# Adding the causal mask of the row-maximum scores on TensorE instead of VectorE

## The chip, the cores and the metric

The kernel runs on the 8 cores of one Trainium2 chip, every core with its own share of the work and no exchange between them. The metric is the device time in microseconds (us) of the slowest core, as the median of several executions.

## The reference

For x of 4 batches x 512 tokens x 256 channels a modulation vector gives six rows of 256 values (sa, ca, ga, sb, cb, gb). Then:

```
h = layernorm(x) * (1 + ca) + sa
x = x + ga * attention1(h)          # 16 heads of 16, causal, softmax(q k / sqrt(16)) v, projection
h = layernorm(x) * (1 + cb) + sb
x = x + gb * (h + silu(rms(h) @ W_in' + mod * (rms(h) @ A) @ B) * (rms(h) @ W_up') @ W_down')
      # mod = 0.1 * tanh(attention2(rms(h)) @ A), attention2 again 16 heads of 16, causal
```

Both attentions mask every key that is later than the query, and the kernel takes the row maximum of the masked scores before the exponential.

## The kernel before

**Shares.** Two cores take one batch. Each computes the whole first attention (512 queries) and its own half of the second (256 queries, 64 of each tile of 128) and of the feed-forward. The tokens are ordered so that a core's own 64 come first in each tile of 128.

**Scores twice.** Queries and keys are split into three bfloat16 parts, laid out as 96 rows (`KROWS`) in `qp` and `kp` by DMAs. An attention works out its scores twice. First, `scores_for_max` (line 907) makes them with queries on the partitions, in pieces: a *piece* is 128 queries of one head against the keys up to them, 128 to 512 columns wide, masked only in its last 128 columns. VectorE's `row_max` (line 716) reduces each piece to one column of `mcol`. When the pieces of a group (two heads in the first attention, four in the second) are done, `turn_max` (line 919) transposes `mcol` on TensorE, `max_rows` (line 725) splits the negated maxima in two bfloat16 rows `mrow`, and SyncE's `maxima` (line 408) sends them by DMA into rows 96 and 97 of the queries. Second, `scores_for_probs` (line 942) makes the scores again, transposed (keys on the partitions), with these two rows subtracting the maximum and an identity matmul of `future` adding the mask (lines 950 and 953); ScalarE takes the exponential (line 593), and `products` (line 956, matmuls at line 969) multiplies by the values.

**The items.** `Attention.max_steps` has five items of scores for each group, in the widths 512, 512, 384+128, 384+128 and 256+256: 8 pieces, 2560 columns. The first attention has 8 groups (64 pieces), the second 4 (32 pieces). In the first a piece is one matmul with 128 queries as weights (96*128). In the second it is two matmuls (96*64), one for each of two heads, the one to PSUM partitions 0 to 63, the other to 64 to 127 (line 915 in both). The items and the transposes (`turn`) share three PSUM banks `MAX`; item i waits until VectorE has read item i-3.

**The order on TensorE** is written out. A ramp of 16 items in the first attention (15 in the second) comes ahead of the first `scores_for_probs`, which waits for the maxima's DMA; in the first attention's ramp a filling matmul (`keep_warm`, line 904) follows each item, in the second's feed-forward matmuls (line 886) come between. From then on `attention` (line 973) issues one or two items, then one step of `scores_for_probs`, then `products` of a finished batch. VectorE does its items in the same order, and four times in each attention `quotients` (line 736), which divides the products by their sums.

**The fused operation.** `row_max` (line 721) is one `tensor_tensor_reduce` for each piece: it reads the piece in PSUM and the mask in SBUF (`past_all`, or `past_own` in the second attention: 512 columns, zeros but for the last 128), adds, writes the sum back to PSUM and takes the maximum. In the trace each is a CUSTOM_DVE_ANT_0 with a DVE_READ_ACCUMULATOR2_ANT behind it. GpSimd makes the two masks at the start (lines 474, 475, 497, 498).

Of the kernel before, what the change touches and what calls it, by code (L numbers as in the profile page):

```python
# [6 lines left out]
BF16 = mybir.dt.bfloat16  # L7
F32R = mybir.dt.float32r
ALU = mybir.AluOpType
ACT = mybir.ActivationFunctionType  # L10

# [2 lines left out]
BATCHES, T, C = 4, 512, 256  # L16
P = 128
# [15 lines left out]
KROWS = TERMS * HD  # L33
MROWS = 2
SCALE = HD ** -0.5
NEG = -3.0e38
# [114 lines left out]
def build(nc, x, c_t, masks, wcols, wrows, wqk1_t, wv1_t, wproj_t, ln, wqk2_t, wv2_t, wo, a_mat, b_mat, win_t, wup_t,  # L151
          wdown_t, out):
    with ExitStack() as ctx:
        def sb(name, shape, dt=F32):
            return ctx.enter_context(nc.sbuf_tensor(name, shape, dt))
# [47 lines left out]
        ident = sb("ident", [P, P])  # L203
        ident_bf = sb("ident_bf", [P, P], BF16)
        mask_sb = sb("mask_sb", [P, 3, P])
        past_all = sb("past_all", [P, T], BF16)
        past_own = sb("past_own", [P, T], BF16)
        future = sb("future", [P, P], BF16)
        ones_bf = sb("ones_bf", [P, P], BF16)
        minus_half = sb("minus_half", [P, TT])  # L210
# [41 lines left out]
        kp = sb("kp", [P, H, T], BF16)  # L252
        vaug = sb("vaug", [P, TT, H, 2 * HD])
        probs = sb("probs", [P, RING, T])
        mcol = sb("mcol", [P, 2, HC])
# [16 lines left out]
        def quarters(ap):  # L272
            return ap.rearrange("p (g c) -> p g c", g=4)[:, :, 0:R]

        def queries(A):
            return qp if A.whole else qp_own
# [5 lines left out]
        def half_of(n):  # L282
            return slice(n * T // 2, (n + 1) * T // 2)
# [6 lines left out]
        MAX, PV = (bank[0], bank[1], bank[7]), (bank[5], bank[6])  # L290
# [173 lines left out]
        def _(pool):  # L464
# [5 lines left out]
            for eye in (ident, ident_bf):  # L470
                ins = pool.affine_select(out=eye[:, :], in_=eye[:, :], compare_op=ALU.not_equal, fill=1.0, base=0,
                                         pattern=[[1, P]], channel_multiplier=-1)
            ins.then_inc(consts_made, 1)
            pool.memset(past_all[:, :], 0.0)
            pool.memset(past_own[:, :], 0.0)
            pool.memset(a_whole[:, :, :], 0.0)
            pool.memset(b_raw[:, :], 0.0).then_inc(zeroed, 1)

# [15 lines left out]

            pool.wait_ge(masks_landed, 16)
            pool.wait_ge(zeroed, 2)
            pool.tensor_copy(past_all[:, T - P:T], mask_sb[:, 0, :])
            pool.tensor_copy(past_own[:, T - P:T], mask_sb[:, 1, :])
            pool.tensor_copy(future[:, :], mask_sb[:, 2, :]).then_inc(masks_made, 1)
            scatters(first)  # L500

# [19 lines left out]
            for k in range(KC):  # L521
                ins = pool.tensor_copy(quarters(a_whole[:, k, :]), a_raw[:, k, :].unsqueeze(1).to_broadcast([P, 4, R]))
# [8 lines left out]
            for n, g in enumerate((1, 3)):  # L531
                rows = slice(g * BLK, (g + 1) * BLK)
# [29 lines left out]
            for p in range(FC // 2 - 1):  # L562

                pool.wait_ge(act_hi_ready, p + 1)
                at = slice(2 * p, 2 * p + 2)
# [3 lines left out]
        def _(act):  # L569
# [12 lines left out]
            def attention(A, between):  # L582
                for n in range(len(A.prob_steps)):
# [8 lines left out]
                    act.wait_ge(A.st_full, n + 1)  # L592
                    act.activation(probs[:, n % RING, :], bank[2 + n % 3][:, :], ACT.Exp, scale=SCALE).then_inc(A.exp_done, 1)  # L593
                    between(n)

            act.wait_ge(c_landed, 16)
            act.activation(c_th[:, :, :], c_sb[:, :, :], ACT.Tanh, scale=0.5).then_inc(c_tanh_ready, 1)
            act.wait_ge(wqk1_landed, 16)
# [6 lines left out]
            for dst, ready in ((h_t[:, 0, :, :], h_hi_ready), (h_whole, h_whole_ready)):  # L605
                for k in range(KC):
                    act.wait_ge(t1_full, k + 1)
                    act.activation(dst[:, k, :], T1[k][:, :], ACT.Identity, scale=sa_ca[:, KC + k:KC + k + 1],
                                   bias=sa_ca[:, k:k + 1]).then_inc(ready, 1)
# [5 lines left out]
            act.copy(mod_row[:, SB], MAX[1][:, 0:C])  # L615
            act.activation(mod_row[:, CB], MAX[1][:, C:2 * C], ACT.Identity, bias=1.0).then_inc(rows_read, 1)

# [17 lines left out]
            def between(n):  # L635
                n = EARLY_PIECES + (n - PIECE_START) // 2 if n >= PIECE_START and (n - PIECE_START) % 2 == 0 else len(pieces)
                if n < len(pieces):
                    round_piece(n)
# [8 lines left out]
            for t in range(TT):  # L647
                act.wait_ge(xh_ready, t + 1)
                ins = act.activation(xn[:, t, :], xh[:, t, :], ACT.Square, scale=C ** -0.5, accum_out=ss[:, t:t + 1])
                if t % 2:  # L650
# [3 lines left out]
            for n in range(2):  # L654
                act.wait_ge(t2_full, n + 1)
                for k in range(KC):
                    act.activation(h_t[:, 0, k, half_of(n)], T2[n][k][:, 0:T // 2], ACT.Identity,  # L657
                                   scale=ln_w[:, 0, k:k + 1]).then_inc(h2_hi_ready, 1)
# [44 lines left out]
        def _(dve):  # L703
# [10 lines left out]
                                      ALU.subtract).then_inc(A.lo_ready, 1)  # L714

            def row_max(A, i, m):
                past, g = (past_all, past_own)[not A.whole], m // (A.group_end[0] + 1)
                dve.wait_ge(A.max_full, i + 1)
                for _, width, at, place in A.max_steps[m]:
                    seen = MAX[i % 3][:, at:at + width]  # L720
                    ins = dve.tensor_tensor_reduce(seen, seen, past[:, T - width:T], 1.0, NEG, ALU.add, ALU.max,  # L721
                                                   mcol[:, g % 2, place:place + 1])
                ins.then_inc(A.max_read, 1)

            def max_rows(A, i, g):
# [56 lines left out]
            for t in range(TT):  # L782
                ins = dve.bn_stats(stats[:, t, :], xt[:, t, :])
            ins.then_inc(stats_ready, 1)
            dve.wait_ge(stats_ready, 1)
            for t in range(TT):
                ins = dve.bn_aggr(mv[:, t, :], stats[:, t, :])
# [22 lines left out]
            for n in range(2):  # L810
                for t in (2 * n, 2 * n + 1):
                    dve.wait_ge(proj_full, t + 1)
                    ins = dve.bn_stats(stats[:, t, :], PROJ[t][:, 0:C])
                ins.then_inc(stats2_ready, 1)
                dve.wait_ge(stats2_ready, n + 1)
                for t in (2 * n, 2 * n + 1):
                    ins = dve.bn_aggr(mv[:, t, :], stats[:, t, :])  # L817
# [44 lines left out]
            for p in range(FC // 2):  # L862
                dve.wait_ge(silu_ready, p + 1)
                at = slice(2 * p, 2 * p + 2)
# [3 lines left out]
            for p in range(FC // 2):  # L868
# [4 lines left out]
                at = slice(2 * p, 2 * p + 2)  # L873
# [7 lines left out]
        def _(pe):  # L881
# [25 lines left out]
            def scores_for_max(A, i, m):  # L907
                heads = [h for piece in A.max_steps[m] for h, _, _, _ in piece[0]]
                if heads[0] % HC == 0 or m == 0:

                    pe.wait_ge(A.scattered[heads[0] // HC], 16 * SCATTERS)
                    pe.wait_ge(A.soft_scattered[heads[0] // HC], 16 * SOFT_SCATTERS)
                for matmuls, width, at, _ in A.max_steps[m]:
                    for h, q, rows, row in matmuls:
                        mm = pe.matmul(MAX[i % 3][row:row + rows, at:at + width], queries(A)[0:KROWS, h, q:q + rows],  # L915
                                       kp[0:KROWS, h, 0:width], start=True, stop=True)
                mm.then_inc(A.max_full, 1)

            def turn_max(A, i, g):
# [22 lines left out]
            def scores_for_probs(A, n):  # L942
                g = max(h for h, _, _ in A.prob_steps[n]) // A.group_heads
                pe.wait_ge(A.max_landed[g], 16 * MROWS * (1 if A.whole else 2))
                if n >= 3:
                    pe.wait_ge(A.exp_done, n - 2)
                to = bank[2 + n % 3]
                for h, kb, at in A.prob_steps[n]:
                    q = kb * A.per_tile
                    pe.matmul(to[:, at:at + A.queries - q], kp[0:KROWS + MROWS, h, kb * P:(kb + 1) * P],  # L950
                              queries(A)[0:KROWS + MROWS, h, q:A.queries], start=True, stop=False)

                    mm = pe.matmul(to[:, at:at + A.per_tile], ident_bf[:, :], future[:, 0:A.per_tile], start=False, stop=True)  # L953
                mm.then_inc(A.st_full, 1)
# [52 lines left out]
            for m in range(2 * KC):  # L1007
                for k in range(KC):
                    mm = pe.matmul(bank[0][:, m:m + 1], wcol_sb[:, k, m * P:(m + 1) * P], c_silu[:, k, :], start=(k == 0),
                                   stop=(k == KC - 1))  # L1010
# [4 lines left out]
            for t in range(TT):  # L1015
                pe.wait_ge(xhat_ready, t + 1)
                for k in range(KC):
                    mm = pe.transpose(T1[k][:, t * P:(t + 1) * P], xh[:, t, k * P:(k + 1) * P], ident[:, :])
# [53 lines left out]
            for t in range(TT):  # L1072
                pe.wait_ge(xn_ready, t + 1)
                for k in range(KC):
                    mm = pe.transpose(T2[t // 2][k][:, t % 2 * P:(t % 2 + 1) * P], xn[:, t, k * P:(k + 1) * P], ident[:, :])
# [90 lines left out]
            for p in range(FC // 2):  # L1166
                for n in range(2):
                    f = 2 * p + n
                    mm = pe.matmul(ZB[p][:, n * TO:(n + 1) * TO], b_parts[:, f * P:(f + 1) * P], zt[:, :], start=False,
                                   stop=(n == 1))  # L1170
# [4 lines left out]
            for act_part, ready, w_parts in ((act_hi, act_hi_ready, (wdown_hi, wdown_lo)), (act_lo, act_lo_ready, (wdown_hi,))):  # L1175
                for f in range(FC):
                    pe.wait_ge(ready, f // 2 + 1)
                    for q in range(SHARE):
                        for w in w_parts:
                            last = act_part is act_lo and f == FC - 1  # L1180
                            mm = pe.matmul(DOWN[q][:, 0:C], act_part[:, f, q * P:(q + 1) * P], w[:, f, :],  # L1181
                                           start=(act_part is act_hi and w is wdown_hi and f == 0), stop=last)
# [59 lines left out]
```

## Time and profile before

| | |
|---|---|
| Time, median of 3 executions | 180.9 us (179.33 to 181.55) |
| Span of the profiled execution, slowest core | 177.1 us (the other cores: 171.3 to 177.0) |
| Time less span (median) | 3.8 us |
| PE (matmul) busy | 142.4 us, 80%, 1067 matmuls |
| PEld (weight load) busy | 90.3 us, 51% |
| DVE (VectorE) busy | 107.1 us, 60% |
| ACT (ScalarE) busy | 70.7 us, 40% |
| POOL (GpSimd) busy | 64.7 us, 37% |
| DVE at line 721: 96 fused operations, 96 accumulator reads | 29.7 + 14.7 us, 13.1 us |
| PE at line 915: 64 + 64 matmuls | 18.8 + 7.2 us |

Starts and windows are in us from the start of the span. A line of the timeline begins with start and duration, and ends, in brackets, with the engine's idle time before it and what ended it. The ends of matmuls are modelled, so their pace is read from start to start. The granted clock is a share of 2.4 GHz; 0.5 is the lower level, 1.2 GHz. The time of the profiled execution by itself is not among the three executions shown; its span lies 3.8 us under their median, and 2.2 to 4.5 us under each of them.

### The profile page before, as it was taken

To read this page: it belongs to the slowest core of one execution; us is meant where nothing else is said; L and a number is where in the kernel's file an instruction comes from. 1 tells how busy PE (TensorE), PEld (TensorE's weight loads), DVE (VectorE), ACT (ScalarE), POOL (GpSimd) and SP (SyncE) were. 2 spreads that over 40 slices of the span, in tenths; PEclk is the share of its full clock that TensorE was granted. 3 is DMA by queue.
4 is the path that set the end of the run, shared out by engine and by line. 5 is a ranking of instruction groups with operands and counts; after the bars stand their busy time and mean duration, and the time that the engine had idled before them with its cause. 6 is when DMAs were issued, how large, how long until landed. Compare 5 with 4: busy or idle time off the path is not lost.

```text
span 177.1 us, 2960 instructions; the slowest of 8 cores (171.3 to 177.1 us)
## 1 busy us (share of the span) xinstructions
PE 142.4 (80%) x1067; PEld 90.3 (51%) x1067; DVE 107.1 (60%) x333; ACT 70.7 (40%) x138; POOL 64.7 (37%) x65
## 2 busy tenths in 40 slices
PE   7685999106975993997999968993799999997963
PEld 2273588002423542533465725993677877653752
DVE  2562149104995979859731777760488755285892
ACT  2036035800003875535664076432022648833400
POOL 7112006994006959270000152279910000090640
PEclk9985599955798799589999999999699999999998
DMA  3899618999998070000000000299980000200001
GB/s 121 214 291 313 234 36 131 122 126 111 120 137 293 6 242 0 3 0 3 5 1 4 0 0 0 62 142 127 114 94 1 7 3 4 60 4 0 2 0 59
DMA packets 11697, 14.12 MB, mean 80 GB/s; under 512 B 2306, under 2 KB 9602, under 8 KB 11682
## 3 DMA queue, kind: packets, MB, share of 16 engines
q1 hardware_dynamic: 10946, 11.97, 33.5%
q0 software_dynamic: 736, 1.97, 8.8%
q8 instruction: 8, 0.13, 0.3%
q14 instruction: 7, 0.06, 0.1%
HBM read 7.82 MB, written 0.26 MB: 46 GB/s over the span
## 4 chain that ended last, share of the span: by engine, by line
PE 46%; DMA 20%; DVE 17%; SPq 7%; issue 3%; ACT 3%; POOL 1%; DVEq 0%; ACTq 0%
DMA kp<-probs 11%; PE bank L915 9%; PE bank L969 8%; PE bank L950 8%; PE bank L886 8%; DMA wrow_sb<-in_wrows 7%; SPq L394 4%; DVE bank L721 4%; DMA qp<-mrow 3%; PE bank L953 3%; DVE act_hi L865 3%; DVE quot L745 2%; PE bank L998 2%; PE bank L1181 1%; PE bank L1042 1%
## 5 line engine op out<-in xcount | busy, mean ns | idle before, releaser
L593 ACT ACTIVATE probs<-bank 128x512 f32<-128x512 f32 x60 | 33.9, 599 | 38.1 <-PE bank L953 37.9
L721 DVE CUSTOM_DVE_ANT_0 bank<-bank,past_all 128x384 f32<-128x384 f32 (+2 forms) x64 | 29.7, 512 | 16.7 <-PE bank L915 16.7
L915 PE MATMUL bank<-kp,qp 96*128 96x384 bf16 (+2 forms) x64 | 18.8, 359 | 13.4 <-DMA kp<-probs 10.0
L904 PE MATMUL bank<-ones_bf 128*128 128x512 bf16 x77 | 24.9, 434 | 3.2 <-DVE mcol L721 1.3
L721 DVE CUSTOM_DVE_ANT_0 bank<-bank,past_own 128x512 f32<-128x512 f32 (+3 forms) x32 | 14.7, 519 | 12.3 <-PE bank L915 12.3
L953 PE MATMUL bank<-future,ident_bf 128*128 128x128 bf16 (+1 forms) x128 | 20.6, 214 | 0.0
L950 PE MATMUL bank<-qp,kp 98*128 98x384 bf16 (+2 forms) x64 | 18.2, 330 | 2.8 <-DMA qp<-mrow 2.6
L915 PEld LDWEIGHTS bank<-kp,qp 96*128 96x128 bf16 x64 | 6.3, 114 | 24.2 <-issue 15.6
L969 PE MATMUL bank<-probs,vaug 128*32 128x256 f32 (+5 forms) x256 | 17.4, 387 | 0.0
L904 PEld LDWEIGHTS bank<-ones_bf 128*128 128x128 bf16 x77 | 8.1, 109 | 12.2 <-issue 3.6
L953 PEld LDWEIGHTS bank<-future,ident_bf 128*128 128x128 bf16 x128 | 12.9, 102 | 2.2 <-issue 1.2
L560 POOL TENSOR_TENSOR wdown_lo<-wdown,wdown_hi 128x2048 fp32r<-128x2048 f32 x1 | 4.5, 4531 | 25.6 <-ACT wdown_hi L691 25.6
L721 DVE DVE_READ_ACCUMULATOR2_ANT mcol<- 128x1 f32 x96 | 13.1, 136 | 0.0
L886 PE MATMUL bank<-h_t,wqk 128*128 128x512 f32 (+1 forms) x48 | 11.7, 403 | 0.2 <-ACT h_t L657 0.2
L741 DVE STREAM_TRANSPOSE ot<-bank 128x512 f32<-128x512 f32 (+1 forms) x8 | 4.6, 577 | 11.6 <-PE bank L969 11.6
L950 PEld LDWEIGHTS bank<-qp,kp 98*128 98x128 bf16 x64 | 6.8, 106 | 8.3 <-DMA qp<-mrow 3.1
L886 PEld LDWEIGHTS bank<-h_t,wqk 128*128 128x128 f32 x48 | 8.9, 205 | 3.2 <-issue 1.7
L481 POOL TENSOR_SCALAR rstd<-mv 128x2 f32<-128x2 f32 (+1 forms) x3 | 0.7, 229 | 26.3 <-DVE mv L817 22.4
L915 PE MATMUL bank<-kp,qp_own 96*64 96x512 bf16 (+3 forms) x64 | 7.2, 333 | 3.7 <-DMA kp<-probs 3.7
L969 PEld LDWEIGHTS bank<-probs,vaug 128*32 128x32 f32 x256 | 6.4, 110 | 6.4 <-issue 3.6
L708 DVE TENSOR_TENSOR probs<-bank,probs 128x512 f32<-128x512 f32 (+1 forms) x8 | 5.0, 619 | 7.5 <-ACT probs L574 7.5
L950 PE MATMUL bank<-qp_own,kp 98*128 98x256 bf16 (+3 forms) x64 | 8.8, 234 | 0.0
(143 smaller groups left out, 268.2 us busy)
## 6 DMA issues: line engine op xcount, KB each, us to landing
kp<-probs POOLq DMA_DIRECT2D x12, 128.0 KB, 8.6
kp<-probs SPq DMA_DIRECT2D x12, 128.0 KB, 10.5
qp<-probs SPq DMA_DIRECT2D x10, 128.0 KB, 11.0
wqk_whole<-in_wqk_t SPq DMA_DIRECT2D x2, 512.0 KB, 10.2
wrow_sb<-in_wrows SPq DMA_DIRECT2D x1, 1024.0 KB, 11.6
win_whole<-in_win_t SPq DMA_DIRECT2D x1, 1024.0 KB, 11.1
wup_whole<-in_wup_t SPq DMA_DIRECT2D x1, 1024.0 KB, 8.1
wdown<-in_wdown_t SPq DMA_DIRECT2D x1, 1024.0 KB, 5.7
```

The source lines that it names most:

```text
L394: eng.dma_start(dst[t * HD:(t + 1) * HD, f // 2 * HC:(f // 2 + 1) * HC, 0:width], part(f, n)[:, 0:width]).then_inc((A.scattered, A.soft_sc ...
L593: act.activation(probs[:, n % RING, :], bank[2 + n % 3][:, :], ACT.Exp, scale=SCALE).then_inc(A.exp_done, 1)
L708: dve.tensor_tensor(rest(f)[:, 0:width], banks[f][:, 0:width], part(f, 0)[:, 0:width], ALU.subtract).then_inc(A.rest_ready, 1)
L721: ins = dve.tensor_tensor_reduce(seen, seen, past[:, T - width:T], 1.0, NEG, ALU.add, ALU.max, mcol[:, g % 2, place:place + 1])
L741: dve.transpose(o.rearrange("p b c -> p (b c)"), PV[u % 2][:, 0:A.queries]).then_inc(A.pv_read, 1)
L865: dve.tensor_tensor(act_hi[:, at, :], gate[:, at, :], up[:, at, :], ALU.mult).then_inc(act_hi_ready, 1)
L886: mm = pe.matmul(to, w[:, w_part, k, cols], src(x_part, k), start=((x_part, w_part, k) == (0, 0, 0)), stop=(last and n_part == len(parts) ...
L904: pe.matmul(to[:, :], ones_bf[:, :], ones_bf[:, :].unsqueeze(1).to_broadcast([P, T // P, P]), start=True, stop=True)
L915: mm = pe.matmul(MAX[i % 3][row:row + rows, at:at + width], queries(A)[0:KROWS, h, q:q + rows], kp[0:KROWS, h, 0:width], start=True, stop= ...
L950: pe.matmul(to[:, at:at + A.queries - q], kp[0:KROWS + MROWS, h, kb * P:(kb + 1) * P], queries(A)[0:KROWS + MROWS, h, q:A.queries], start= ...
L953: mm = pe.matmul(to[:, at:at + A.per_tile], ident_bf[:, :], future[:, 0:A.per_tile], start=False, stop=True)
L969: mm = pe.matmul(PV[u % 2][row:row + 2 * HD, q:A.queries], vaug[:, kb, h, :], probs[:, n % RING, at:at + A.queries - q], start=(kb == 0), ...
```

## The change

The masks shrink to their last 128 columns. In `scores_for_max` each piece gets a third (first attention: second) matmul, which adds the mask to the piece's last 128 columns: the identity as weights, the mask's 128 columns as the moving operand, full 128 rows by 128 columns of the array. `row_max` becomes a plain maximum over PSUM, one `tensor_reduce` for a piece, and one for both pieces of an item 256+256. It writes nothing back to PSUM and reads no mask. GpSimd leaves out two memsets of the start.

```diff
--- before.py
+++ after.py
@@ -8,6 +8,7 @@
 F32R = mybir.dt.float32r
 ALU = mybir.AluOpType
 ACT = mybir.ActivationFunctionType
+AXIS = mybir.AxisListType
 
 
 
@@ -203,8 +204,8 @@
         ident = sb("ident", [P, P])
         ident_bf = sb("ident_bf", [P, P], BF16)
         mask_sb = sb("mask_sb", [P, 3, P])
-        past_all = sb("past_all", [P, T], BF16)
-        past_own = sb("past_own", [P, T], BF16)
+        past_all = sb("past_all", [P, P], BF16)
+        past_own = sb("past_own", [P, P], BF16)
         future = sb("future", [P, P], BF16)
         ones_bf = sb("ones_bf", [P, P], BF16)
         minus_half = sb("minus_half", [P, TT])
@@ -471,8 +472,6 @@
                 ins = pool.affine_select(out=eye[:, :], in_=eye[:, :], compare_op=ALU.not_equal, fill=1.0, base=0,
                                          pattern=[[1, P]], channel_multiplier=-1)
             ins.then_inc(consts_made, 1)
-            pool.memset(past_all[:, :], 0.0)
-            pool.memset(past_own[:, :], 0.0)
             pool.memset(a_whole[:, :, :], 0.0)
             pool.memset(b_raw[:, :], 0.0).then_inc(zeroed, 1)
 
@@ -494,8 +493,8 @@
 
             pool.wait_ge(masks_landed, 16)
             pool.wait_ge(zeroed, 2)
-            pool.tensor_copy(past_all[:, T - P:T], mask_sb[:, 0, :])
-            pool.tensor_copy(past_own[:, T - P:T], mask_sb[:, 1, :])
+            pool.tensor_copy(past_all[:, :], mask_sb[:, 0, :])
+            pool.tensor_copy(past_own[:, :], mask_sb[:, 1, :])
             pool.tensor_copy(future[:, :], mask_sb[:, 2, :]).then_inc(masks_made, 1)
             scatters(first)
 
@@ -714,12 +713,15 @@
                                       ALU.subtract).then_inc(A.lo_ready, 1)
 
             def row_max(A, i, m):
-                past, g = (past_all, past_own)[not A.whole], m // (A.group_end[0] + 1)
+                g, pieces = m // (A.group_end[0] + 1), A.max_steps[m]
                 dve.wait_ge(A.max_full, i + 1)
-                for _, width, at, place in A.max_steps[m]:
-                    seen = MAX[i % 3][:, at:at + width]
-                    ins = dve.tensor_tensor_reduce(seen, seen, past[:, T - width:T], 1.0, NEG, ALU.add, ALU.max,
-                                                   mcol[:, g % 2, place:place + 1])
+                if len(pieces) == 2 and pieces[0][1] == pieces[1][1]:
+                    width, first_at, second_at = pieces[0][1], pieces[0][3], pieces[1][3]
+                    ins = dve.tensor_reduce(mcol[:, g % 2, first_at:second_at + 1:second_at - first_at],
+                                            MAX[i % 3][:, 0:2 * width].rearrange("p (n w) -> p n w", n=2), AXIS.X, ALU.max)
+                else:
+                    for _, width, at, place in pieces:
+                        ins = dve.tensor_reduce(mcol[:, g % 2, place:place + 1], MAX[i % 3][:, at:at + width], AXIS.X, ALU.max)
                 ins.then_inc(A.max_read, 1)
 
             def max_rows(A, i, g):
@@ -912,8 +914,11 @@
                     pe.wait_ge(A.soft_scattered[heads[0] // HC], 16 * SOFT_SCATTERS)
                 for matmuls, width, at, _ in A.max_steps[m]:
                     for h, q, rows, row in matmuls:
-                        mm = pe.matmul(MAX[i % 3][row:row + rows, at:at + width], queries(A)[0:KROWS, h, q:q + rows],
-                                       kp[0:KROWS, h, 0:width], start=True, stop=True)
+                        pe.matmul(MAX[i % 3][row:row + rows, at:at + width], queries(A)[0:KROWS, h, q:q + rows],
+                                  kp[0:KROWS, h, 0:width], start=True, stop=False)
+
+                    mm = pe.matmul(MAX[i % 3][:, at + width - P:at + width], ident_bf[:, :],
+                                   (past_own, past_all)[A.whole][:, :], start=False, stop=True)
                 mm.then_inc(A.max_full, 1)
 
             def turn_max(A, i, g):
```

## Rows read from the trace of the kernel before

**Rows 1.** Cores: span and mean granted clock.

```profile
core 4: 177.1 us, clock 0.900
```

**Rows 2.** Page, the chain that ended last, by engine.

```profile
PE 46%; DMA 20%; DVE 17%; SPq 7%; issue 3%; ACT 3%; POOL 1%; DVEq 0%; ACTq 0%
```

**Rows 3.** Windows: length, PE, PEld, DVE, ACT, POOL busy, clock, DMA share, GB/s.

```profile
56.80:60.00 3.20, 3.20 (x18) 2.11 (x17) 3.01 (x13) 2.19 (x5) 3.20 (x3) 0.52 0.13 28
60.00:67.70 7.70, 7.70 (x78) 4.02 (x76) 6.68 (x29) 6.32 (x13) 5.80 (x2) 1.00 0.45 139
67.70:70.60 2.90, 0.21 (x4) 0.01 (x1) 2.83 (x5) 1.45 (x3) 2.75 (x2) 0.92 0.00 0
70.60:76.60 6.00, 6.00 (x26) 2.42 (x26) 4.06 (x18) 2.86 (x5) 2.56 (x2) 0.50 0.01 2
...
128.70:147.00 18.30, 18.30 (x207) 13.85 (x207) 14.14 (x62) 8.07 (x16) 0.28 (x1) 1.00 0.20 24
```

**Rows 4.** Windows of line 915: length, PE busy, PEld busy, clock, DMA.

```profile
55.10:66.30 11.20, 5.37 (x19) 1.87 (x19) 0.85 0.47 143
...
70.50:80.60 10.10, 4.21 (x13) 1.22 (x13) 0.68 0.01 2
...
84.20:99.90 15.70, 0.78 (x4) 0.28 (x4) 1.00 0.01 3
124.80:128.00 3.20, 1.49 (x8) 0.62 (x8) 0.50 1.06 109
```

**Rows 5.** Timeline, first attention: start, duration, engine, line; idle before.

```profile
54.72 0.41 POOL L522 COPY a_parts_whole<-a_raw 128x64 f32<-128x64 f32 x2 [12.72 <-DMA wo_sb<-in_wo]
...
55.10 0.39 PE L950 MATMUL bank<-qp,kp 98*128 98x512 bf16 x1 [2.58 <-DMA qp<-mrow]
```

**Rows 6.** Timeline, VectorE, first attention.

```profile
60.61 0.45 DVE L721 CUSTOM_DVE_ANT_0 bank<-bank,past_all 128x256 f32<-128x256 f32 x1
...
60.99 0.13 DVE L721 DVE_READ_ACCUMULATOR2_ANT mcol<- 128x1 f32 x1
60.99 0.72 DVE L721 CUSTOM_DVE_ANT_0 bank<-bank,past_all 128x512 f32<-128x512 f32 x1
...
61.64 0.72 DVE L721 CUSTOM_DVE_ANT_0 bank<-bank,past_all 128x512 f32<-128x512 f32 x1
...
68.02 1.84 DVE L745 TENSOR_TENSOR quot<-ot,rden 128x256 f32<-128x256 f32 x1
69.79 0.68 DVE L721 CUSTOM_DVE_ANT_0 bank<-bank,past_all 128x512 f32<-128x512 f32 x1
```

**Rows 7.** Timeline, VectorE, second layer norm.

```profile
99.93 0.79 DVE L813 BATCH_NORM_STATS2 stats<-bank 128x6 f32<-128x256 f32 x2 [1.05 <-PE bank L1042]
```

**Rows 8.** Timeline, TensorE, first attention.

```profile
57.36 0.31 PE L953 MATMUL bank<-future,ident_bf 128*128 128x128 bf16 x1
57.47 0.63 PE L915 MATMUL bank<-kp,qp 96*128 96x384 bf16 x2
...
60.80 0.22 PE L953 MATMUL bank<-future,ident_bf 128*128 128x128 bf16 x1
60.85 0.38 PE L915 MATMUL bank<-kp,qp 96*128 96x512 bf16 x1
...
70.59 0.61 PE L915 MATMUL bank<-kp,qp 96*128 96x384 bf16 x2 [2.69 <-DVE mcol L721]
```

**Rows 9.** Timeline, TensorE, second attention, around line 915.

```profile
133.47 0.84 PE L915 MATMUL bank<-kp,qp_own 96*64 96x384 bf16 x10
134.25 1.69 PE L886 MATMUL bank<-g_t,win 128*128 128x256 f32 x12
...
139.95 0.19 PE L953 MATMUL bank<-future,ident_bf 128*128 128x64 bf16 x1
140.07 0.41 PE L915 MATMUL bank<-kp,qp_own 96*64 96x512 bf16 x2
140.41 0.28 PE L950 MATMUL bank<-qp_own,kp 98*128 98x256 bf16 x1
```

## The prediction

> **What bounds the kernel now.** I read the cores first: the slowest one, core 4, sets the time, at 177.1 us and a mean clock of 0.900 [rows 1]. Then the chain that ended last, by engine: TensorE has 46% of it, VectorE 17% [rows 2]. That is a mean over stages, so I cut the span into windows. The change touches two stages, the first attention (41.5 to 99.9 us) and the second (124.8 to 156.2 us). In both main loops the matmul engine has no gap: it is busy 7.70 of 7.70 us from 60.0 on, 3.20 of 3.20 and 6.00 of 6.00 in two stretches whose clock is 0.52 and 0.50, and 18.30 of 18.30 in the second attention from 128.7 on, where VectorE is busy 14.14 [rows 3]. The exceptions are two stalls in the first attention, of which the larger is 67.7 to 70.6, with TensorE busy 0.21 us and VectorE 2.83 [rows 3]. There VectorE does the quotients, one of whose operations takes 1.84 us, and TensorE's next scores wait 2.69 us for a maximum [rows 6, 8]. The smaller, near 83 us, has the same pattern and is half as long. The ramp of the first attention ends in another wait: TensorE is idle 2.58 us for the DMA of the maxima, until 55.10 [rows 5].
>
> So VectorE, from which work is taken, is on the path only in the two stalls, and TensorE, to which work is given, nearly everywhere else.
>
> **VectorE, per piece.** Fused operations start 0.38 us apart at 256 columns and 0.65 us at 512 [rows 6]: 0.27 us for 256 columns (1.04 ns each), and 0.12 us fixed. The accumulator read starts with the next fused operation, so its 0.13 us overlaps and can't be taken as a saving of its own. A group of 8 pieces and 2560 columns costs 2.67 + 8 x 0.12 = 3.6 us. No plain reduction is in the trace. The nearest row is a statistics operation that reads 256 columns of PSUM: two take 0.79 us [rows 7], with a duration of 0.42 each, so they start some 0.36 apart, 0.09 us over the columns. With seven operations the group becomes 2.67 + 7 x 0.09 = 3.3 us, 0.28 saved, and one 512 operation 0.62 in place of 0.65. Bounds: nothing fixed at all, 2.67 us (0.9 saved for a group); or no overlap, every operation at the 0.19 us by which its duration exceeds its columns (0.72 less 0.53 [rows 6]), 4.0 us (0.4 lost). I take 0.03 us saved for a 512 operation, since the statistics row is nearest in kind.
>
> The Trainium skill's page "VectorE: DVE Perf Modes" (Rules for kernel authors) calls `tensor_reduce` the slowest VectorE operation, to be expected at one element per cycle. Its cycle tables (The TRN2 errata) put a lone fp32 operation at (N+151)/0.96 ns; an estimate by that page is 691 ns for 512 columns if nothing overlapped, so 0.04 us lost and not 0.03 saved. The rows above, where starts are closer together than durations, speak for the overlap.
>
> **TensorE, the masks.** Line 953 is already this operation: identity weights, 128 moving columns. At the upper clock the next matmul starts 0.055 us after it (60.80 to 60.85), at the lower 0.107 (57.36 to 57.47, rounded up to 0.11 in the row) [rows 8]; its weight load is hidden. It can't be less than the 128 columns' time, and I see no reason for more where its neighbours are full-width too.
>
> **First attention.** Matmuls of line 915 are pieces here. 19 lie on TensorE's own path before the first stall and 13 between the stalls, and 4 after them [rows 4]; of these 36, 7 and 6 fall in the two stretches at the lower clock. The masks add 23 x 0.055 + 13 x 0.107 = 2.66 us. The 6 other pieces of the main loop are issued while TensorE is ahead of VectorE at a stall, and cost nothing; if a stall went, each would cost its 0.055. At a stall two 512 operations and the quotients are VectorE's path [rows 6], so the two stalls give back 4 x 0.03 = 0.1 us (bounds: 0.5 back, 0.4 lost). What is late behind a stall is then TensorE again.
>
> The ramp's 22 pieces are covered. The first 12 stand ahead of the first transpose, and at the lower clock delay it by up to 12 x 0.107 = 1.3 us. But its maxima travel behind the weights: they land at 55.10, just after `wo_sb`, which SyncE issues ahead of them (line 438), at 54.72 [rows 5], so the backlog sets the landing, not the issue. I take 0.2 us; bounds 0 and 1.3. The rest of the ramp has the 2.58 us idle ahead of 55.10 to fit in. First attention: 2.66 + 0.2 - 0.12 = 2.74 us.
>
> **Second attention.** 32 masks, the first 4 at clock 0.50 (8 matmuls are 4 pieces) [rows 4]: 28 x 0.055 + 4 x 0.107 = 1.97 us. There is a second cost. A piece here is two matmuls of 64 output columns, and the pace shows that they run side by side: a run of ten (5 pieces, 1536 columns a side, 0.64 us at 2.4 GHz) is followed after 0.78 us, a run of two (512 a side, 0.213) after 0.34 [rows 9]. Both leave the same 0.13 us over the columns. Going in costs as well: behind the 64-column matmul at 139.95 the first narrow one starts 0.12 us later, where 64 columns need 0.03 [rows 9]. So a run of narrow matmuls pays 0.09 us at its start and 0.13 at its end, 0.22 together, however long it is. Now the timeline has 11 such runs in the stage (8, 10, 6, 10, 6, 4, 4, 2, 6, 4 and 4 matmuls). The mask matmul is full width and stands behind every piece, so there will be 32. 21 more x 0.217 = 4.56 us. Bounds: nothing, if the array goes over to a matmul into the same bank without the pause, and 0.25 a run (5.3 us), if all of the 0.12 at a run's start is the pause. I take the sum measured, since both ends of each new run are the transitions that the rows show.
>
> The Trainium skill's page "TensorEngine Tiling (Array Packing)" (Key Properties) has the rule that speaks against this edit: "Changing tiling mode (not just tile) drains the TensorE". By that rule the 21 extra runs pay, as in the sum above; were it not to hold for a mask on the same bank, the sum would be lower by the 4.6 us.
>
> VectorE's 0.28 us for each group pays nothing here, since TensorE has no gap to give back [rows 3]. Second attention: 1.97 + 4.56 = 6.53 us.
>
> **The rest.** Two memsets less on GpSimd at 2 us lie ahead of a wait of some 4 us for VectorE's statistics, so they are worth nothing. The path behind each attention moves as it is.
>
> **Sum.** 2.74 + 6.53 = 9.3 us. The profiled span becomes 177.1 + 9.3 = 186.4 us. The median stands 3.8 us above that span, and I leave that distance as it is: 180.9 + 9.3 = 190.2 us. That is 5.1% slower; a measurement of this kernel can tell about 2% (3.6 us) from no change.
>
> **The rivals.**
>
> 1. *No pause between narrow and full matmuls* when both write one bank: the 4.6 us fall away, 185.6 us. For it: nothing in the trace shows such a pair on one bank. Against it: the runs ahead of line 950 and of line 886 show the same gap, with other banks, weights and types behind it. 15%.
>
> 2. *The clock rises.* The masks fill TensorE's gaps, and the two stretches at 0.52 and 0.50 [rows 3] run at the upper level: 1.6 + 3.0 us back, and 13 masks at 0.055, another 0.7. 190.2 - 5.3 = 184.9 us. For it: the second such stretch starts behind the stall of 2.9 us, and other cores show shorter ones. Against it: the masks shorten that stall by only 3 x 0.055 = 0.17 us. 10%.
>
> 3. *VectorE sets the pace* (the other side). If TensorE's busy time is only modelled and its scores wait for VectorE to free a bank at every item, the masks and pauses fit in those waits, and 9 groups of the two main loops save 0.28 us each: 180.9 - 2.5 = 178.4 us, not slower. It decides from the point where VectorE's time for an item exceeds TensorE's for item and step together. Place for it: 67.7 to 70.6. Against it: outside the stalls TensorE's starts follow one another by their column counts, and in the second attention VectorE is idle 4 of 18.3 us. 6%.
>
> 4. *The plain maximum is slower* than the fused one (4.0 us a group): VectorE then paces the first main loop, 5 groups x 0.4 us on top, 192.2 us. 7%.
>
> **How the numbers follow.** My forecast has 62%. The range of 80% goes from 184.7, just under rivals 1 and 2, to 193.5, which holds rival 4, or the bounds of the ramp and of the runs together. Slower than 2% (over 184.5): all of the forecast and rival 4, most of rivals 1 and 2, 0.88. Within 2%: rival 3 and a part of 2, 0.09. Faster: 0.03.
>
> **What would show it.** Of the changed kernel: 96 more matmuls at a new line with about 0.055 us to the next start; in the second attention 32 separate runs of line 915, a 512 piece and its mask taking 0.09 + 0.213 + 0.13 + 0.055 us; that stage longer by 6.5 us and the first main loop by 2.5; the maxima still landing within 0.5 us of `wo_sb`; plain maxima of 512 columns 0.62 us apart. A gap of VectorE's making at line 915 in the second attention, or the second stage longer by only 2 us, would prove the sum wrong.

## The result, and the profile after

The changed kernel takes 187.68 us in the median of 4 executions (185.83 to 193.8), beside 181.23 us for the kernel before (4 executions). The ratio is 1.031, with a 95% interval from 1.020 to 1.041: 3.6 to 7.5 us slower, where 9.3 us (ratio 1.051) were forecast; so the forecast of 190.2 us lies outside what was measured, though the measured time lies inside its range. Where stage lengths of single runs are compared below, cores of a die whose clock was lowered in that stage (0.81 or less in the second main loop, where all other cores have 1.00) are left out.

The slowest core of the profiled execution is core 3, 6.9 us over the slowest of before [rows 1]. The chain has more of TensorE (52%, before 46% [rows 2]), and three groups are new. First the cores, then the page:

```profile
core 3: 184.0 us, clock 0.907
```

```profile
PE 52%; DVE 19%; DMA 18%; issue 3%; SPq 3%; ACT 2%; POOL 1%; DVEq 0%; ACTq 0%
...
L724 DVE TENSOR_REDUCE mcol<-bank 128x1 f32<-128x384 f32 (+1 forms) x72 | 33.7, 502 | 31.3 <-PE bank L920 30.7
...
L920 PE MATMUL bank<-past_all,ident_bf 128*128 128x128 bf16 x64 | 13.0, 234 | 0.0
...
L720 DVE TENSOR_REDUCE mcol<-bank 128x2 f32<-128x512 f32 x12 | 8.2, 687 | 7.8 <-PE bank L920 7.8
```

The mean of the 8 cores' spans went from 174.5 to 181.7 us. I cut each core at the first matmul of line 915 (917 after) and at the first of line 950 (955), in either attention, at the first statistics operation of the second layer norm, and at the last matmul of line 950 (955), which ends the second main loop. Means of the 8 cores, in us:

| Stage | Before | After | Difference | Forecast |
|---|---|---|---|---|
| First attention, ramp | 12.8 | 13.1 | +0.4 | +0.2 |
| First attention, main loop | 44.0 | 44.6 | +0.6 | +2.5 |
| From there to the second attention | 25.1 | 25.0 | -0.1 | 0 |
| Second attention, ramp | 12.5 | 17.0 | +4.4 | +4.6 |
| Second attention, main loop | 19.3 | 21.3 | +2.0 | +2.0 |

(Differences are taken before rounding. The forecast for the second attention is its own sum, parted by where the pieces and runs lie: 20 pieces and 15 extra runs in the ramp, 12 pieces and 6 extra runs behind it.) The windows of its two stages, on core 4 before and on core 3 after (columns as in [rows 3]):

```profile
124.90:136.60 11.70, 11.70 (x90) 8.72 (x90) 8.96 (x38) 2.34 (x4) 4.08 (x1) 0.86 0.66 68
136.60:155.90 19.30, 19.30 (x282) 14.37 (x279) 10.61 (x43) 13.23 (x27) 1.37 (x1) 1.00 0.08 17
```

```profile
123.00:141.50 18.50, 18.50 (x110) 12.21 (x111) 9.24 (x20) 2.34 (x4) 3.95 (x1) 0.72 0.40 44
141.50:162.80 21.30, 21.30 (x293) 15.67 (x292) 9.64 (x25) 13.19 (x26) 1.34 (x1) 1.00 0.07 15
```

TensorE is busy for the whole of each window, before and after. The main loops have one and the same clock, 1.00, and differ by 2.0 us. All 8 cores agree on that to 0.1 us. The ramps differ in clock too (0.86 and 0.72 here), so for them only the means of all cores say something. In the timeline of TensorE on core 3, the second attention's items answer to [rows 9]:

```profile
145.56 0.19 PE L958 MATMUL bank<-future,ident_bf 128*128 128x64 bf16 x1
145.68 0.41 PE L917 MATMUL bank<-kp,qp_own 96*64 96x512 bf16 x2
146.02 0.23 PE L920 MATMUL bank<-past_own,ident_bf 128*128 128x128 bf16 x1
146.08 0.27 PE L955 MATMUL bank<-qp_own,kp 98*128 98x256 bf16 x1
...
149.04 0.35 PE L917 MATMUL bank<-kp,qp_own 96*64 96x384 bf16 x2
149.33 0.23 PE L920 MATMUL bank<-past_own,ident_bf 128*128 128x128 bf16 x1
149.49 0.25 PE L917 MATMUL bank<-kp,qp_own 96*64 96x128 bf16 x2
```

The reader is to see four distances. From the 64-column matmul at 145.56 to the first narrow one of the item it is 0.12 us, as before. From there to the mask 0.34, as it was to line 950 before. From the mask to the next full-width matmul 0.06. And from a mask to the next narrow run (149.33 to 149.49) 0.16, the mask's 0.055 and a pause of 0.10. So a piece that used to be part of a longer run now pays for an end and a new start.

VectorE's timeline, first attention, core 3:

```profile
58.14 0.69 DVE L720 TENSOR_REDUCE mcol<-bank 128x2 f32<-128x512 f32 x1 [1.31 <-PE bank L920]
58.74 0.68 DVE L724 TENSOR_REDUCE mcol<-bank 128x1 f32<-128x512 f32 x1
...
62.66 0.76 DVE L724 TENSOR_REDUCE mcol<-bank 128x1 f32<-128x384 f32 x2 [2.26 <-PE bank L920]
63.33 0.27 DVE L733 TENSOR_SCALAR mrow<-bank 8x128 bf16<-8x128 f32 x1
...
66.39 0.69 DVE L724 TENSOR_REDUCE mcol<-bank 128x1 f32<-128x512 f32 x1 [0.53 <-PE bank L920]
67.00 0.71 DVE L743 STREAM_TRANSPOSE ot<-bank 128x512 f32<-128x512 f32 x1
```

The operation behind a plain maximum over 512 columns starts 0.60 us later (58.14 to 58.74, where the first takes two pieces of 256) or 0.61 (66.39 to 67.00, a transpose), where a fused one was followed by the next after 0.65 [rows 6]; 384 + 128 columns take 0.67 for two operations. A group is 2 x 0.61 + 2 x 0.67 + 0.60 = 3.2 us in place of 3.6.

The ramp ended as forecast: on core 3 the maxima land at 52.23, 0.3 us behind `wo_sb`. But a second wait for a later group's maxima has come at 57.31, which core 4 did not have before (of that execution's cores one had it, core 7, with 0.74 us):

```profile
51.92 0.41 POOL L521 COPY a_parts_whole<-a_raw 128x64 f32<-128x64 f32 x2 [12.48 <-DMA wo_sb<-in_wo]
...
52.23 0.39 PE L955 MATMUL bank<-qp,kp 98*128 98x512 bf16 x1 [1.62 <-DMA qp<-mrow]
...
57.31 0.39 PE L955 MATMUL bank<-qp,kp 98*128 98x512 bf16 x1 [1.65 <-DMA qp<-mrow]
```

### The profile page after: what moved, and what is told of

It is laid out like the page before. It is cut to its first block, busy times and chain, and to the rows that moved or that the text cites. A ratio compares the mean times of both kernels' runs of the same rounds, so it can differ in the third digit from the quotient of the medians.

```text
span 184.0 us, 3042 instructions; the slowest of 8 cores (179.0 to 184.0 us)
## 1 busy us (share of the span) xinstructions
PE 151.1 (82%) x1163; PEld 97.7 (53%) x1163; DVE 102.7 (56%) x225; ACT 71.0 (39%) x138; POOL 64.0 (35%) x63
## 4 chain that ended last, share of the span: by engine, by line
PE 52%; DVE 19%; DMA 18%; issue 3%; SPq 3%; ACT 2%; POOL 1%; DVEq 0%; ACTq 0%
DMA kp<-probs 11%; PE bank L917 9%; PE bank L974 8%; PE bank L888 8%; PE bank L955 6%; PE bank L920 5%; DVE mcol L724 4%; DMA wcol_sb<-in_wcols 4%; DMA qp<-mrow 3%; PE bank L906 3%; DVE act_hi L867 3%; SPq L395 3%; PE bank L958 2%; DVE quot L747 2%; PE bank L1003 1%
## 5 line engine op out<-in xcount | busy, mean ns | idle before, releaser
L724 DVE TENSOR_REDUCE mcol<-bank 128x1 f32<-128x384 f32 (+1 forms) x72 | 33.7, 502 | 31.3 <-PE bank L920 30.7
L906 PE MATMUL bank<-ones_bf 128*128 128x512 bf16 x77 | 25.4, 441 | 2.9 <-DVE mcol L724 1.1
L958 PE MATMUL bank<-future,ident_bf 128*128 128x128 bf16 (+1 forms) x128 | 19.8, 209 | 0.0
L955 PE MATMUL bank<-qp,kp 98*128 98x384 bf16 (+2 forms) x64 | 16.6, 306 | 3.5 <-DMA qp<-mrow 3.3
L917 PE MATMUL bank<-kp,qp_own 96*64 96x512 bf16 (+3 forms) x64 | 11.6, 360 | 3.9 <-DMA kp<-probs 3.9
L920 PE MATMUL bank<-past_all,ident_bf 128*128 128x128 bf16 x64 | 13.0, 234 | 0.0
L958 PEld LDWEIGHTS bank<-future,ident_bf 128*128 128x128 bf16 x128 | 12.5, 99 | 0.4 <-issue 0.3
L720 DVE TENSOR_REDUCE mcol<-bank 128x2 f32<-128x512 f32 x12 | 8.2, 687 | 7.8 <-PE bank L920 7.8
L888 PE MATMUL bank<-h_t,wqk 128*128 128x512 f32 (+1 forms) x48 | 10.5, 374 | 0.2 <-ACT h_t L656 0.2
L888 PEld LDWEIGHTS bank<-h_t,wqk 128*128 128x128 f32 x48 | 8.1, 188 | 2.4 <-issue 1.1
L920 PEld LDWEIGHTS bank<-past_all,ident_bf 128*128 128x128 bf16 x64 | 6.7, 105 | 2.3 <-issue 1.7
```

The lines of the kernel that those rows point to most:

```text
L720: ins = dve.tensor_reduce(mcol[:, g % 2, first_at:second_at + 1:second_at - first_at], MAX[i % 3][:, 0:2 * width].rearrange("p (n w) -> p ...
L724: ins = dve.tensor_reduce(mcol[:, g % 2, place:place + 1], MAX[i % 3][:, at:at + width], AXIS.X, ALU.max)
L888: mm = pe.matmul(to, w[:, w_part, k, cols], src(x_part, k), start=((x_part, w_part, k) == (0, 0, 0)), stop=(last and n_part == len(parts) ...
L906: pe.matmul(to[:, :], ones_bf[:, :], ones_bf[:, :].unsqueeze(1).to_broadcast([P, T // P, P]), start=True, stop=True)
L920: mm = pe.matmul(MAX[i % 3][:, at + width - P:at + width], ident_bf[:, :], (past_own, past_all)[A.whole][:, :], start=False, stop=True)
```

## The experiments

Three things were open. Is the price in the second attention a pause at a change of width, and not something else that a mask has to wait for? Why did the first attention cost so little? And what is VectorE's lighter work worth? Eight kernels were run, in two groups, each group on one chip with runs of the kernel before beside them. The readings are stage lengths, since in the second main loop these agree from core to core to 0.1 us where the clock is equal; whole times are given where the executions allow a ratio.

**1. Masks in the first attention alone.** The second keeps the fused operation and its 512-column mask.

```diff
-                        pe.matmul(MAX[i % 3][row:row + rows, at:at + width], queries(A)[0:KROWS, h, q:q + rows],
-                                  kp[0:KROWS, h, 0:width], start=True, stop=False)
-                    mm = pe.matmul(MAX[i % 3][:, at + width - P:at + width], ident_bf[:, :],
-                                   (past_own, past_all)[A.whole][:, :], start=False, stop=True)
+                        mm = pe.matmul(MAX[i % 3][row:row + rows, at:at + width], queries(A)[0:KROWS, h, q:q + rows],
+                                       kp[0:KROWS, h, 0:width], start=True, stop=not (A.whole))
+                    if A.whole:
+                        mm = pe.matmul(MAX[i % 3][:, at + width - P:at + width], ident_bf[:, :],
+                                       (past_own, past_all)[A.whole][:, T - P:T], start=False, stop=True)
```

> The masks go to TensorE in the first attention alone; the second keeps the fused operation of before. Theory A (the price of a mask is its 0.055 us where TensorE is the pace, and part of it is won back from VectorE's lighter work): the main loop of the first attention is 0.6 us longer than before at an equal clock (43.1 to 43.7 us at clock 0.96), the second attention's main loop stays at 19.3 us, the whole is 0.5 to 1.0 us slower, ratio 1.003 to 1.006. Rival B (the prediction's own sum for this stage, nothing won back): first main loop 2.5 us longer, ratio 1.015.

Medians 180.73 us, and 181.9 for before; no ratio could be formed. Second main loop 19.3 us. First main loop: 43.6 to 44.9 us on four cores at clock 0.96. B's 45.6 us is out, and A is near, if a little low: the core with 44.9 has a second wait for maxima, of 1.18 us.

**2. Masks in the second attention alone.** The same edit with `not A.whole` for `A.whole`, and the plain maximum likewise.

> The masks go to TensorE in the second attention alone; the first keeps the fused operation. Theory A: the second attention's main loop takes 21.3 us in place of 19.3 and its ramp 17.0 in place of 12.4, as in the changed kernel, whatever the first attention does; the whole is 6.4 us slower, ratio 1.035. Rival C (the two stages' costs hang together, by the phase of the clock or by a shifted transfer): main loop or ramp differ from those by over 0.5 us in the mean of the cores.

Ratio 1.040 (1.022 to 1.057). Second main loop 21.3 us on each of six cores, ramp 17.1 in their mean, as in the changed kernel. The two attentions' costs stand apart from each other, and the slowdown is the second one's. C is out.

**3. Narrow masks.** The changed kernel, with each mask of the second attention added by the same width of matmul as the scores.

```diff
-                    mm = pe.matmul(MAX[i % 3][:, at + width - P:at + width], ident_bf[:, :],
-                                   (past_own, past_all)[A.whole][:, :], start=False, stop=True)
+                    for _, _, rows, row in matmuls:
+                        mm = pe.matmul(MAX[i % 3][row:row + rows, at + width - P:at + width], ident_bf[:, row:row + rows],
+                                       (past_own, past_all)[A.whole][:, :], start=False, stop=True)
```

> The changed kernel, with the second attention's mask added by two matmuls of 64 output columns (half of the identity as weights each) in place of one of 128, so that the array never changes its column width inside an item; the same sums are accumulated at the same places. Theory A (a pause at each change between 64-column and full-width matmuls, 0.22 us a run): the 21 extra pauses go, main loop of the second attention 19.3 + 12 x 0.055 = 20.0 us, ramp 12.4 + 1.3 = 13.7 us, the whole 3 us over before, ratio 1.015. Rival D (the pause is the mask's wait until the scores that it adds to have left the array, whatever the width): main loop stays at 21.3 us, ramp 17.0, ratio 1.03.

Ratio 1.015 (0.993 to 1.037), which by itself excludes neither theory. The second main loop does: 20.0 us on six cores. Their ramp is 13.1 us in the mean, 0.6 under A's 13.7 and far from D's 17.0. TensorE's timeline on core 0:

```profile
141.27 0.41 PE L917 MATMUL bank<-kp,qp_own 96*64 96x512 bf16 x2
141.51 0.23 PE L921 MATMUL bank<-past_own,ident_bf 128*64 128x128 bf16 x2
141.57 0.33 PE L917 MATMUL bank<-kp,qp_own 96*64 96x384 bf16 x2
...
141.85 0.22 PE L921 MATMUL bank<-past_own,ident_bf 128*64 128x128 bf16 x2
142.01 0.28 PE L956 MATMUL bank<-qp_own,kp 98*128 98x256 bf16 x1
```

A 512 piece is followed by its mask after 0.24 us (0.213 are its columns), the mask by the next narrow piece after 0.06, and only the end of the item (141.85 to 142.01) has the pause. The masks add to the same sums at the same places as before, so it isn't the adding that waits. D is out: the pause belongs to the change of width.

**4. No masks.** The mask matmuls left out; `pool.tensor_copy(future[:, :], mask_sb[:, 2, :])` becomes `pool.memset(future[:, :], 0.0)`.

> The changed kernel without the mask matmuls, and with zeros as the mask of the transposed scores, so it leaves out the causal mask inside each diagonal block; every other instruction is the changed kernel's. It shows what VectorE's plain maximum is worth by itself. Theory A (TensorE is the pace but for the stalls): second attention's main loop 19.3 us as before, first main loop 0.5 to 1.5 us shorter than before, ratio 0.992 to 0.997. Rival E (VectorE sets the pace in the loops): 9 to 12 groups save 0.28 us each, 2.5 to 3.4 us, ratio 0.981 to 0.986, with the second main loop under 18.8 us.

Medians 182.83 us and 181.9 for before, no ratio. Second main loop 19.3 us, ramp 12.3: VectorE's lighter work is worth nothing there, and E is out. First main loop: 42.0 and 42.5 us on the two cores at clock 0.96, so 0.8 us shorter than before at that clock. But the mean of all cores is 44.0, as before, since three of them had a clock of 0.86. The gain exists and was lost again to the clock.

**5. The masks' columns without VectorE's relief.** The kernel before, with `past_all[:, 0:P]` (zeros) as the moving operand of the added matmul.

```diff
-                                       kp[0:KROWS, h, 0:width], start=True, stop=True)
+                                       kp[0:KROWS, h, 0:width], start=True, stop=False)
+                    mm = pe.matmul(MAX[i % 3][:, at + width - P:at + width], ident_bf[:, :],
+                                   (past_own, past_all)[A.whole][:, 0:P], start=False, stop=True)
```

> The kernel before with a full-width identity matmul of 128 columns of zeros behind every piece, in both attentions; VectorE keeps the fused operation that adds the mask. So TensorE has all the work of the changed kernel and VectorE has lost none. Theory A (in the first attention masks and plain maximum add up, at clock 0.96: 43.1 us before, 42.25 with the plain maximum alone, 43.7 with both): first main loop 44.5 us at clock 0.96; second main loop 21.3 us as in the changed kernel. Theory F (the matmuls themselves are mostly hidden in the first attention, whatever VectorE does): 43.7 us or less at clock 0.96. Theory G (the extra matmuls keep TensorE's clock up in the first main loop): no core below clock 0.92 there, where 9 of 24 cores of the kernels without them were.

Ratio 1.038 (1.028 to 1.049). Second main loop 21.4 us: the slowdown is wholly TensorE's. First main loop 45.1 us on the one core at clock 0.96 (core 3), but 0.83 of it is a wait for a later group's maxima:

```profile
60.43 0.39 PE L955 MATMUL bank<-qp,kp 98*128 98x512 bf16 x1 [0.83 <-DMA qp<-mrow]
...
67.63 0.34 PE L916 MATMUL bank<-kp,qp 96*128 96x384 bf16 x1 [2.33 <-DVE mcol L722]
```

Without that wait it is 44.3, near A's 44.5. It is one core, so F (43.7) is unlikely, not excluded. Core 7, whose clock was 1.00 there, says the same: 43.8 us, 1.19 of them such a wait, beside 40.7 for the one core of run 4 at 1.00, so 1.9 us more; by A it is 2.25 at clock 0.96, by F 1.45 at most. On six cores at 0.92 to 0.93 the median is 45.5, beside 45.3 for 13 cores with both edits and 44.2 for 5 with neither. G is borne out: no core is under 0.92. The stage between the attentions took 24.1 us here and 25.1 before, as the DMA of the second attention's keys (`kp<-probs`) took some 1 us less (7.5 to 7.7 us, 8.4 to 8.8 before); the cause stays open, and no reading here rests on it.

**6. Masks doubled.** The changed kernel with 512-column masks, whose zeros are moved first and whose last 128 columns behind them.

```diff
+                    for n in (0, T - P):
+                        mm = pe.matmul(MAX[i % 3][:, at + width - P:at + width], ident_bf[:, :],
+                                       (past_own, past_all)[A.whole][:, n:n + P], start=False, stop=(n > 0))
```

> The changed kernel with a second full-width identity matmul of 128 columns of zeros behind every piece, so the masks' columns are doubled and the changes of width are not. Theory A: second main loop 21.3 + 12 x 0.055 = 22.0 us, second ramp 17.0 + 1.3 = 18.3 us in the mean of the cores, first main loop 1.5 us longer than the changed kernel's at equal clock. Rival H (each full-width matmul behind a narrow one pays, so that it is the number of mask matmuls that costs 0.27 us each): second main loop 24.5 us.

Second main loop 22.0 us on six cores (A: 22.0; H: 24.5). Ramp 18.5 in their mean (A: 18.3). TensorE's timeline, core 3:

```profile
143.28 0.35 PE L919 MATMUL bank<-kp,qp_own 96*64 96x384 bf16 x2
143.57 0.28 PE L923 MATMUL bank<-past_own,ident_bf 128*128 128x128 bf16 x2
143.78 0.25 PE L919 MATMUL bank<-kp,qp_own 96*64 96x128 bf16 x2
```

From the pair of masks to the next narrow run it is 0.21 us, twice 0.053 and a pause of 0.10. The columns doubled and the pause did not. The first main loop took 45.4 us on one core at 0.96, 1.7 over the changed kernel's cores that have no second wait for maxima (43.7; A: 1.5), and 47.4 on another, which has such a wait of 1.77.

**7. Narrow runs joined.** The kernel before, with an even number of new items at each step of the second main loop.

```diff
             self.before.append(done)
+        if not self.whole:
+            start = self.before[0]
+            self.before = [min(n + (n - start) % 2, len(self.items)) for n in self.before]
```

> The kernel before with the second attention's score items issued in pairs where the order allows, so that its main loop has 4 runs of 64-column matmuls in place of 6; no mask matmul. Theory A (0.22 us for a run): second main loop 19.3 - 2 x 0.22 = 18.9 us, ramp unchanged. Rival D (no cost of a run by itself): 19.3 us.

19.1 us on six cores, so 0.2 us of the expected 0.4. The run from the other side holds in direction and gives a little under half the size. Core 3:

```profile
133.11 0.76 PE L919 MATMUL bank<-kp,qp_own 96*64 96x384 bf16 x8
133.81 0.28 PE L954 MATMUL bank<-qp_own,kp 98*128 98x256 bf16 x1
...
139.88 0.69 PE L919 MATMUL bank<-kp,qp_own 96*64 96x384 bf16 x8
140.50 0.28 PE L954 MATMUL bank<-qp_own,kp 98*128 98x256 bf16 x1
```

Eight matmuls of 1024 columns a side would take 0.427 + 0.13 = 0.56 us; the two runs took 0.70 and 0.62. Something else of 0.06 to 0.14 us stands inside a joined run. In the first run the weight loads show a part of it:

```profile
133.46 0.14 PEld L919 LDWEIGHTS bank<-kp,qp_own 96*64 96x64 bf16 x4 [0.21 <-DVE mcol L725]
```

They wait for VectorE to free the bank, as the items now come two at a time. The run at 139.88 has no such wait and is 0.08 us shorter; what its 0.06 us are stays open.

**8. The two that cost nothing, together.** Masks and plain maximum in the first attention (run 1), items in pairs in the second (run 7).

> Masks on TensorE with the plain maximum in the first attention alone, and the pairs of items in the second. Theory A: second main loop 18.9 us, first main loop as in the run with the first attention alone, the whole between 0.995 and 1.003 of before, not to be told from it. Theory G, if the higher clock of the first main loop counts for the slowest core: 0.985 to 0.995.

180.5 us, and 181.7 for before: ratio 0.994 (0.989 to 0.9999). Second main loop 19.1 us. That is 0.6% less than before, within the 2% under which this kernel's times count as equal. The ratio lies just under A's 0.995 to 1.003 and in G's 0.985 to 0.995, and its interval reaches into both, so the whole time doesn't decide. The first main loop of the profiled execution was no shorter than before (45.6 in the mean; 48.3 on core 3, with a second wait for maxima of 2.56), so G's gain is not shown by it.

## Why the prediction was right or wrong

*The second attention: right in mechanism and size.* Forecast 6.53 us; measured 6.4 in the mean of the cores. The masks at 0.055 us each: shown by the main loops of runs 3 (0.7 us for 12 over before) and 6 (0.7 for 12 more). The pause of 0.22 us for each of the 21 extra runs: shown by run 3, which takes only the pauses away and gets the main loop that the sum gives to 0.1 us. For the ramp the sum is shown less sharply, since its clock differs from core to core and run to run: the narrow masks' ramp came 0.6 us under its own sum. That VectorE's relief pays nothing there: shown by run 4, and by run 5 from the other side. The rival without a pause (185.6 us) and the one with VectorE as the pace (178.4) both fall with the second main loop's 21.3 us.

*The first attention: the step that failed.* The term "2.66 + 0.2 - 0.12 = 2.74" was mis-sized: in the mean it measured 1.0, 0.4 in the ramp and 0.6 in the main loop. The ramp lay within its bounds. In the main loop what failed is the sentence that VectorE "is on the path only in the two stalls". I read only the slowest core, and that one had run at the lower clock just behind the large stall (70.6 to 76.6 [rows 3]), which let VectorE catch up. On a core at clock 0.96 it doesn't. Core 3 of the kernel before, TensorE behind the stall:

```profile
67.34 0.39 PE L915 MATMUL bank<-kp,qp 96*128 96x384 bf16 x2 [2.68 <-DVE mcol L721]
67.57 0.38 PE L950 MATMUL bank<-qp,kp 98*128 98x512 bf16 x1
67.79 0.22 PE L953 MATMUL bank<-future,ident_bf 128*128 128x128 bf16 x1
68.11 0.39 PE L915 MATMUL bank<-kp,qp 96*128 96x256 bf16 x2
```

The matmul at 67.79 has 128 columns (0.055 us), and the next one starts 0.32 us later: a wait that the modelled ends of the matmuls cover. The weight load of the matmul at 68.11 names it:

```profile
68.10 0.11 PEld L915 LDWEIGHTS bank<-kp,qp 96*128 96x128 bf16 x2 [0.43 <-DVE mcol L721]
```

The view of line 915's waits, weight loads and matmuls together over both attentions, says the same: on core 4 it waited 16 times for VectorE (10.8 us in all), on core 1, at the lowest clock, 14 times (10.0), on cores 2, 5 and 3 it was 22, 21 and 20 times (12 to 13 us), and after the change 11 to 15 times (8.0 to 9.9 us). So a part of the masks lies in gaps, and VectorE's relief, forecast to give back 0.12 us, gives back 0.8 at clock 0.96 (run 4, without masks). With the masks in place it is less: 0.3 us at 0.92 to 0.93 (run 5 beside both edits). The group's saving was also larger than taken: 0.4 us in place of 0.28. The stalls themselves shrank from 2.68 and 1.34 us (core 3 before) to 2.27 and 1.09 (core 0 after, same clock):

```profile
68.15 0.34 PE L917 MATMUL bank<-kp,qp 96*128 96x384 bf16 x1 [2.27 <-DVE mcol L724]
...
79.48 0.39 PE L906 MATMUL bank<-ones_bf 128*128 128x512 bf16 x1 [1.09 <-DVE mcol L724]
```

The runs part this. VectorE's relief alone leaves 2.63 and 1.26 us (run 4), the masks alone 2.33 and 1.17 (run 5), and a second set of masks takes another 0.33 and 0.17 (run 6, 1.94 and 0.92). So some six masks are hidden in the larger stall and three in the smaller, nine in place of the six of the prediction.

A part of what remained is a wait that the prediction did not have: the second wait for maxima, over 0.1 us on 3 of 24 cores with neither edit in the first attention and on 14 of 32 with both, 0.13 and 0.46 us a core in the mean. Where it is missing, at clock 0.96, the main loop takes 43.7 us with both edits and 42.9 with neither (medians of 10 and 7 cores), so 0.8 us for masks and relief together. Why it comes more often was not tried.

*The clock: a rival that holds in part.* It was given 10%, for the two low stretches of core 4. Over all runs, of 32 cores without masks in the first attention 13 had a mean clock under 0.92 in its main loop, of 40 with them none (run 6 not counted). A core at 0.96 needs 43.0 us with neither edit and 44.1 with both (medians of 9 and 19 cores), and the means of all are 44.2 (24 cores) and 44.9 (32): 1.1 us apart at equal clock, 0.7 as they come. Runs 4 and 5 point to the extra matmuls and not to VectorE's change: plain maximum without masks, 3 of 8 cores under 0.92; masks without it, none of 8. With 8 cores each that is not proof. So the clock gives back some 0.4 us, not the rival's 5.3. Why the clock stays up with the added matmuls was not tried; some of them do lie in what were gaps.

*The slower plain maximum* (192.2 us) falls with the 0.61 us between starts.

*What stays open.* 7.2 us were added to the mean span, which is within the interval of 3.6 to 7.5 but near its end. Medians of so few executions, with a spread of over 3 us in the kernel before alone, don't decide whether the slowest core gained from the higher clock as well.

## What to carry to other kernels

Before a small full-width matmul goes between narrow ones, count the runs of equal width in the timeline: here each new run cost 0.22 us, four times the added matmul, and splitting it into matmuls of the neighbours' width took the cost away. A second engine's relief is to be read on cores at both levels of the clock, since a slow TensorE hides that the other engine is the pace behind a stall. And read the pace from start to start, or the rows of the weight loads: a gap of 0.3 us stood in no matmul's idle time.

## What the runs showed of the hardware

A run of 64-column matmuls pays 0.09 to 0.11 us at its start and 0.13 at its end at the upper clock, whatever its length (1 to 5 pieces) and whichever operation follows: scores, transpose, feed-forward or a mask into its own bank. The Trainium skill's page "TensorEngine Tiling (Array Packing)" (Key Properties) has switching modes drain the array; these runs agree, with 21.3 us where the width changes and 20.0 where it doesn't.

The fused add, write and maximum over 512 columns of PSUM (0.65 us) is hardly dearer than the plain maximum (0.61): the second input, the write back and the accumulator read, which lies under the next operation, cost 0.04 us together. The page "VectorE: DVE Perf Modes" of the Trainium skill (The TRN2 errata) gives an fp32 `tensor_tensor` add (N+151)/0.96 ns, 691 for N = 512. The duration of the plain maximum over 512 columns agrees (0.69 us). Its next operation starts 0.08 us sooner than that, so here the formula is not the pace of operations that follow one another.
